# Attention scores on 64-row tiles, weight folds in another PSUM bank, filler products, and a new order of loads

**Trace summary.** The page is one execution under the profiler, slowest core; times in us unless marked ns, Lnnn a source line. Parts: engine busy times, 40 slices in busy tenths (PEclk is TensorE's granted clock), DMA queues, the critical chain, the costliest instruction groups (busy, mean ns, idle before and its releaser), DMA issues.

```text
span 438.8 us, 8776 instructions
## 1 busy us (share of the span) xinstructions
PE 382.5 (87%) x3245; PEld 271.0 (62%) x3245; DVE 272.6 (62%) x547; ACT 201.9 (46%) x329; POOL 173.4 (40%) x291
## 2 busy tenths in 40 slices
PE   0678789999999999999898999987799999499893
PEld 0624255444454545454455789976599999499892
DVE  6525594899999788974334879632455555275641
ACT  1010103664656656677775544433355655345430
POOL 8465401434426333434410077780024344135340
PEclk9999755998999999999999999996899999889998
DMA  3350140098400000000200016319214234223326
GB/s 75 130 139 4 25 126 22 24 271 290 131 1 1 1 1 2 2 1 1 97 0 1 1 56 212 103 49 210 85 23 63 45 62 77 61 25 38 39 24 240
DMA packets 30348, 30.26 MB, mean 69 GB/s; under 512 B 12089, under 2 KB 26831, under 8 KB 29752
## 3 DMA queue, kind: packets, MB, share of 16 engines
q1 hardware_dynamic: 24568, 23.45, 18.1%
q0 software_dynamic: 5472, 5.53, 7.9%
q10 hardware_dynamic: 272, 0.79, 0.5%
HBM read 14.55 MB, written 15.86 MB: 69 GB/s over the span
## 4 chain that ended last, share of the span: by engine, by line
PE 53%; DVE 14%; DMA 10%; issue 9%; POOL 6%; ACT 4%; SPq 2%; POOLq 1%; ACTq 0%; DVEq 0%
PE psT L990 13%; PE psV L907 7%; DVE maxp L1399 6%; POOL expert_rows L622 5%; PE psS L979 5%; PE psM L684 3%; DMA stream<-Yo,ids 3%; PE psT L880 3%; PE psM L671 3%; DMA raw<-in_L_ffn_We 3%; PE psM L792 2%; PE psT L840 2%; PE psS L927 2%; PE psT L846 2%; PE psS L880 1%
## 5 line engine op out<-in xcount | busy, mean ns | idle before, releaser
L609 POOL TENSOR_SCALAR_AFFINE_SELECT PQ<-PQ 128x256 f32<-128x256 f32 x128 | 51.4, 418 | 99.3 <-ACT PQ L1085 99.3
L990 PE MATMUL psT<-W,hs 128*128 128x256 f32 x528 | 78.2, 289 | 0.0
L990 PEld LDWEIGHTS psT<-W,hs 128*128 128x128 f32 x528 | 70.6, 195 | 0.6
L1399 DVE TENSOR_REDUCE maxp<-psT 128x8 f32<-128x1024 f32 x53 | 64.3, 1220 | 9.0 <-PE psT L846 8.7
L1085 ACT ACTIVATE PQ<-psT 128x1024 f32<-128x1024 f32 x64 | 54.9, 864 | 27.5 <-PE psT L880 27.1
L1140 ACT ACTIVATE h<-psS,b1e 128x256 f32<-128x256 f32 x88 | 41.5, 475 | 44.2 <-PE psS L979 43.1
L1536 DVE CAST hs<-h 128x512 fp32r<-128x512 f32 x44 | 18.8, 427 | 60.5 <-ACT h L1140 60.5
L907 PE MATMUL psV<-PQ,Vst 128*32 128x256 f32 (+3 forms) x512 | 48.4, 455 | 0.0
L648 POOL DMA_INDIRECT stream<-Yo,ids x22 | 38.8, 1765 | 12.0 <-POOL ids L644 8.6
L979 PE MATMUL psS<-Xt,W 102*128 102x256 f32 x176 | 36.2, 302 | 7.6 <-ACT Xt L1129 7.3
L719 PE MATMUL psT<-W,hl 128*128 128x256 f32 x128 | 38.6, 301 | 0.3 <-DVE LG L1464 0.3
(11 more groups left out here) (227 smaller groups left out, 675.3 us busy)
## 6 DMA issues: line engine op xcount, KB each, us to landing
raw<-in_L_ffn_We SPq DMA_DIRECT2D x8, 1024.0 KB, 10.4
expert_rows<-pad SPq DMA_DIRECT2D x6, 832.0 KB, 10.4
tile_rows<-expert_rows SPq DMA_DIRECT2D x11, 204.0 KB, 2.6
stream<-acc SPq DMA_DIRECT2D x3, 512.0 KB, 5.0
out<-stream SPq DMA_DIRECT2D x3, 512.0 KB, 6.2
W<-W SPq DMA_DIRECT2D x4, 272.0 KB
W<-flo SPq DMA_DIRECT2D x8, 136.0 KB
wqkv<-in_L_attn_w_qkv ACTq DMA_DIRECT2D x1, 768.0 KB, 5.2
```

What stands on the lines that cost most here:

```text
L609: nc.gpsimd.affine_select(out=d, in_=d, compare_op=ALU.is_ge, fill=0.0, base=0, pattern=[[0, 2], [1, P]], channel_multiplier=-1).then_inc( ...
L990: done = mm(o, hs[:, b, x, P * k:P * (k + 1)], W2[W2_OF[e]][:, w, b, :], start=(b == 0 and k == 0 and n == 0), stop=(b == EB - 1 and n == ...
L1399: v.tensor_reduce(dst, src, AX.X, ALU.max).then_inc(max_done, 1)
```

**Starting point.**

| | us |
|---|---|
| median of 3 runs | 442.03 |
| lowest, highest | 441.02, 445.44 |
| the profiled execution: its own time | 440.58 |
| its span in the profile | 438.8 |

**Task.**

```python
coeff = jax.nn.softmax(coeff_weight[x], axis=-1)          # 4 numbers for each token
bases = base_embed_weight + lang_bias
h = jnp.einsum('bsn,nd->bsd', coeff, bases) * 16 + lang_bias[2] * 0.1
q, k, v = jnp.split(layernorm(h) @ w_qkv, 3, axis=-1)     # 16 heads of 16
att = jnp.where(causal, jnp.einsum('bhqd,bhkd->bhqk', q, k) * 16 ** -0.5, -jnp.inf)
h = h + (softmax(att) @ v) @ w_proj
z = layernorm(h)
probs = softmax(gelu(z @ rW1 + rb1) @ rW2 + rb2)          # top 2 of 4 experts
h = h + sum_e weight_e * (gelu((z * chosen_e) @ We1[e] + be1[e]) @ We2[e] + be2[e])
```

**Modification.** Scores and masks use 64 rows of the array instead of 32, with four masked copies of the keys instead of two; a mask takes two products on each bank in place of four. Folds go into psV (before PV needs it, and again after the last PV) with their own semaphores, a second raw weight buffer and further tiles for the low part. Products of ones (`fill`) are put ahead of nine early steps. The copy of the base rows that the first products need is loaded from ScalarE's queue, w_proj is loaded before the token gather, and some stores, loads and the last spread move to other queues. The step numbers are new. Cut:

```diff
-AT = dict(BcT=-67.23, QKV=-58.14, ..., gather1=-50.1, ..., M=-14.62, McT=0.81, fold00=2.58, fold10=7.29, fold11=10.54, fold20=31.3, fold21=36.74, ...
+AT = dict(BcT=-66.85, QKV=-65.26, ..., gather1=-61.98, ..., M=-55.58, McT=-53.5, fold00=3.5, fold10=6.5, fold11=9, fold20=12, fold21=16.23, ...
...
+FILL = {('BcT',): 19, ('QKV',): 8, ('Arep',): 2, ('KT', 0): 8, ('QA', 0, 0): 8, ('S', 0, 0): 12, ('M',): 14,
+        ('McT',): 5, ('G',): 7}
+FILL_N = 2 * P
...
-MISC = (..., "M", "McT", "G2", "fold", "shift", ...
+MISC = (..., "M", "McT", "G2", "shift", ...
...
-    UK = [place(f"UK{i}", [P, 2, SEQ + P], F32R) for i in range(2)]
+    UK = [place(f"UK{i}", [P, 4, SEQ + P], F32R) for i in range(2)]
...
+flo_of = (flo_r, flo, flo_2, flo, flo)
...
+            raw1.append(place("raw1_1", [P, KD, HID], over=list(over_k)))
...
             def fold(item):
                 _, f, ch = item
+                if fold_before[item]:
+                    pe.wait_ge(fold_read, fold_before[item])
+                if fold_before[item] == folds_first:
+                    pe.wait_ge(zs_done, BATCH)
...
-                    pe.wait_ge(raw1_in, 16 * f)
-                    src = raw1
+                    pe.wait_ge(raw1_in[f - 1], 16)
+                    src = raw1[f == 2]
                 for k in range(KD):
-                    last = mm(psM[0:ZF, :], McT[:, k, :], src[:, k, 512 * ch:512 * (ch + 1)],
+                    last = mm(psV[0:ZF, :], McT[:, k, :], src[:, k, 512 * ch:512 * (ch + 1)],
                               start=(k == 0), stop=(k == KD - 1))
...
+            def fill(n):
+                for _ in range(n):
+                    mm(psT[:, 3, 0:FILL_N], ones_b[:, :], ones_b[:, :].rearrange("p (o c) -> p o c", o=1).broadcast_to(
+                        [P, FILL_N // P, P]), start=True, stop=True, skip_group_check=True)
...
             for item in order:
                 kind = item[0]
+                fill(FILL.get(item, 0))
...
-                    for n in range(4):
+                    rows_of_tile = lambda i: slice(64 * i, 64 * i + 64)
+                    for n in range(2):
                         for i in range(2):
-                            r = slice(32 * (2 * (k // 5) + i), 32 * (2 * (k // 5) + i) + 32)
+                            r = rows_of_tile(i)
...
-                            mm(ends[:, :, 32 * n:P], eye4[r, n, :],
-                               neg4[r, n:n + 1, 32 * n:P].broadcast_to([32, blocks, P - 32 * n]),
+                            mm(ends[:, :, 64 * n:P], eye2[r, n, :],
+                               neg2[r, n:n + 1, 64 * n:P].broadcast_to([64, blocks, P - 64 * n]),
                                start=(n == 0), stop=False, skip_group_check=True)
...
-                    for s in range(2):
+                    for s in range(4):
                         nc.gpsimd.tensor_scalar(UK[b % 2][:, s, 0:SEQ], KTs[:, :], side_mask[:, s:s + 1], 1.0,
                                                 ALU.mult, ALU.mult).then_inc(keys_ready, 1)
...
                 sp.dma_start(idx[:, :], x.rearrange("b (t p) -> p (b t)", p=P)).then_inc(idx_in, 16)
-                for p0 in (0, 4 * HEADS):
-                    sp.dma_start(raw_b[p0:p0 + NB, 0, :], base_w).then_inc(bases_in, 16)
...
+                load_bases(sp, 4 * HEADS, bases2_in)
+                sp.dma_start(wproj[:, :, :], w_proj.rearrange("(k p) n -> p k n", p=P)).then_inc(wproj_in, 16)
...
-            spread(0)
-            spread(1)
-            load_raw1(1)
-            spread(2)
+            spread(sp, 0)
+            spread(sp, 1)
             load_raw1(2)
+            spread(sp, 2)
             load_raw2(1)
...
+            load_bases(act, 0, bases_in)
             act.dma_start(wqkv[:, :, :], w_qkv.rearrange("(k p) n -> p k n", p=P)).then_inc(wqkv_in, 16)
```

More of the change, by code:

```diff
@@ L60 @@
 KB_AT = {0: (0, 512), 1: (512, 896), 2: (1024, 1280), 3: (896, 1024)}
[L66 to L73, removed]
@@ L74 @@
-AT1 = {('soft', 0): -61.24, ('mix', 0): -58.26, ('CT', 0): -57.16, ('H0', 0): -57.04, ('H1', 0): -56.97,
[L75 to L78, removed]
[7 rows of a table removed]
-       ('zab', 2): 106.85, ('ZA0', 2): 107.37, ('ZA1', 2): 116.67, ('soft', 3): -51.95, ('mix', 3): -34.27,
[4 rows of a table removed]
+AT = dict(BcT=-66.85, QKV=-65.26, Arep=-54.83, gather1=-61.98, gather2=25.02, gather3=-18.61, more_consts=-13.48,
+          M=-55.58, McT=-53.5, fold00=3.5, fold10=6.5, fold11=9, fold20=12, fold21=16.23, w20=50.94, soft=-45.98,
+          mix=-44.11, CT=-42.29, H0=-19.85, H1=-31.08, rstd=-25.83, keys=-21.91, KT=-23.79, variants=11.48,
+          QA0=-5.09, QA1=7.73, values=7.73, max=20.38, shift=23.99, T=26.0, PV=38.57, PVstep=2.1, Zs=78.89, ZT=61.52,
+          ZF=69.82, H20=54.86, H21=92.43, rstd2=86.65, zab=92.42, ZA0=127.41, ZA1=101.28, up=199.37, upc=9.03,
+          ups=2.17, logits=10.18, LT=13.52, ex=236.31, down=2.75, comb=2.67, route=3.91, FZ0=5.93, FZ1=10.16,
+          FZ2=17.39, FZ3=21.51, FZs=1.09, fold30=4.04, fold31=5.89, w21=70.91, w22=9.3, w2s=4.48, places=4.94)
@@ new lines @@
+AT1 = {('soft', 0): -61.24, ('mix', 0): -58.26, ('CT', 0): -57.16, ('H0', 0): -57.04, ('H1', 0): -56.97,
+       ('rstd', 0): -56.44, ('keys', 0): -54.6, ('KT', 0): -54.2, ('QA0', 0): -53.9, ('variants', 0): -51.45,
+       ('values', 0): 6.55, ('QA1', 0): 10.5, ('Zs', 0): 74.75, ('ZT', 0): 76.37, ('ZF', 0): 80.3, ('H20', 0): 85.85,
+       ('H21', 0): 89.87, ('rstd2', 0): 91.46, ('zab', 0): 94.33, ('ZA0', 0): 99.3, ('ZA1', 0): 105.24,
+       ('soft', 1): -32.94, ('CT', 1): -32.63, ('mix', 1): -31.95, ('rstd', 1): -30.46, ('H0', 1): -29.71,
[3 rows of a table added]
+       ('ZA1', 1): 113.15, ('soft', 2): -46.47, ('mix', 2): -35.16, ('CT', 2): -32.14, ('rstd', 2): -25.88,
[3 rows of a table added]
+       ('ZA0', 2): 107.37, ('ZA1', 2): 116.67, ('soft', 3): -50.71, ('mix', 3): -31.17, ('rstd', 3): -30.74,
[4 rows of a table added]
@@ L153, in step_order @@
     return [item for _, _, item in sorted(at)]
-MISC = ("BcT", "G", "QKV", "Arep", "KT", "QA", "M", "McT", "G2", "fold", "shift", "ZT", "ZF", "H2", "ZA",
+FILL = {('BcT',): 19, ('QKV',): 8, ('Arep',): 2, ('KT', 0): 8, ('QA', 0, 0): 8, ('S', 0, 0): 12, ('M',): 14,
+        ('McT',): 5, ('G',): 7}
+FILL_N = 2 * P
+MISC = ("BcT", "G", "QKV", "Arep", "KT", "QA", "M", "McT", "G2", "shift", "ZT", "ZF", "H2", "ZA",
         "LT", "FZ", "FH", "places")
@@ L166, in tower_kernel @@
     ring_at = {item: n for n, item in enumerate(ring)}
-    misc_at = {item: n for n, item in enumerate([i for i in order if i[0] in MISC] + list(LATE))}
+    misc_at = {item: n for n, item in enumerate(i for i in order if i[0] in MISC)}
     at = [(nc.sbuf_base + 31) // 32 * 32]
@@ L181, in tower_kernel @@
     ident = place("ident", [P, P])
-    eye4 = place("eye4", [P, 4, P], BF16)
-    neg4 = place("neg4", [P, 4, P], BF16)
+    eye2 = place("eye2", [P, 2, P], BF16)
+    neg2 = place("neg2", [P, 2, P], BF16)
     head_mask = place("head_mask", [P, UH])
     head_mask_q = place("head_mask_q", [P, UH])
-    side_mask = place("side_mask", [P, 2])
+    side_mask = place("side_mask", [P, 4])
+    head_mask_v = place("head_mask_v", [P, UH])
     lo_rows8 = place("lo_rows8", [P, UH])
@@ L204, in tower_kernel @@
     rows_b = place("rows_b", [P, 2, D])
+    wqkv_at = list(at)
     wqkv = place("wqkv", [P, KD, 3 * D])
+    flo_r = place("flo_r", [ZF, RHID], F32R, over=wqkv_at)
     wproj = place("wproj", [P, KD, D])
@@ L247, in tower_kernel @@
     ZAB = place("ZAB", [P, 2, NT * P], F32R)
-    raw1 = place("raw1", [P, KD, HID])
+    raw1 = [place("raw1", [P, KD, HID])]
     flo = place("flo", [ZF, HID], F32R)
@@ L258, in tower_kernel @@
     rb2b = place("rb2b", [P, E])
-    lo_at = [at[0] + EB * D * 4]
+    lo_at, w20_at = [at[0] + EB * D * 4], list(at)
     W2 = [place("W2_0", [P, 2, EB, D], F32R)]
@@ L275, in tower_kernel @@
     VBexp = place("VBexp", [P, 2, 2 * UH * NB])
-    M2c = place("M2c", [P, D])
-    rawr = place("rawr", [P, KD, RHID])
+    M2c = place("M2c", [P, D], over=[over_p[0]])
+    rawr = place("rawr", [P, KD, RHID], over=w20_at)
+    flo_2 = place("flo_2", [ZF, HID], F32R, over=w20_at)
+    flo_of = (flo_r, flo, flo_2, flo, flo)
     acc = [place(f"acc{i}", [P, TB, D], over=over_k) for i in range(2)]
@@ L280, in tower_kernel @@
         lo_at = [over_k[0] + EB * D * 4]
+        if e == 1:
+            raw1.append(place("raw1_1", [P, KD, HID], over=list(over_k)))
         raw2.insert(1, place(f"raw2_{e}", [P, EB, D], over=lo_at))
@@ L324, in tower_kernel @@
     idx_in, bases_in, wqkv_in, wproj_in = sem("idx_in"), sem("bases_in"), sem("wqkv_in"), sem("wproj_in")
-    rawr_in, raw1_in, small_in = sem("rawr_in"), sem("raw1_in"), sem("small_in")
+    rawr_in, small_in = sem("rawr_in"), sem("small_in")
+    raw1_in = [sem(f"raw1_in{e}") for e in range(E)]
     raw2_in = [sem(f"raw2_in{e}") for e in range(E)]
@@ L344, in tower_kernel @@
     hi_ready, lo_ready = sem("hi_ready"), sem("lo_ready")
```

(156 more changed lines are left out.)

**Predicted.** The prediction took TensorE's program order to set the attention stage's pace, VectorE's row maxima close behind. Gains of 11 us (folds), 4 (masks) and some 3 (head) made 18 us off 442: 424 us, range 410 to 436.

**Effect.** Faster: a run takes 8.2% less time than it did.

| | before | changed | ratio, 95% interval |
|---|---|---|---|
| median of 4 runs each, us | 443.56 | 407.65 | 0.9181 [0.9107, 0.9256] |
| span of the profiled execution, us | 438.8 | 405.7 | |

A forecast was written before the change was run, and what follows sets the result against it.

The forecast's parts named there:

- The first two units: Early attention stage: folds freed from one another's spreads and weight loads gain 11 of 13.5 us excess.
- 13.5 us of excess: First two attention units: 25.9 us each against 19.2 for the other six, an excess of about 13.5 us.
- the step that failed: Expert stage behind attention: it should only shift, with no gain of its own counted.
- The masks: Attention score groups: mask products fall from eight to four, with two fifths fewer columns, counted as 4 us.
- that cap: Attention stage: VectorE sat idle only 10.7 us for scores, which limits the mask gain to 4 us.
- The head: Before the first scores: early loads and a raised clock bring the first score some 3 us forward.
- The slow side: TensorE order: 83 fillers, up to 24.8 us, come after inputs are ready; clock stays low, 450 us; slower 0.07.

**Why the forecast missed: the experts did not only shift.**

**Main cause.** The change took two chains of DMA waits off the path. In the early attention stage, folding the router and expert weights no longer waits, weight by weight, for the spread and the load of the one before: with that load chain (and the old places of the folds in the order) put back, the kernel took 421.5 us instead of 407.7, a loss of 13.9 us by the medians and 15.3 by the ratios to the kernel before. In the expert stage, the last spread of folded weights no longer runs beside the sums of the first expert: with it put back on the sync queue, the kernel took 413.3 us, a loss of 5.7 us by the medians and 8.1 by the ratios. With both put back it took 427.7 us, 20.1 us more than the changed kernel in the same series, of some 36 us gained in all. No run put back the 64-row score tiles, the folds' own bank or the order of the early loads. Of the 33.1 us between the two profiles, 3.5 lie ahead of the first row maximum, 2.4 in the pace of the later attention units, 1.4 between these and the experts, and 4.2 in the first two expert tiles.

**The first two units: right cause, too small a size.** The forecast read from the chain that the first two units were held by a spread of 5.60 us and a load of 12.71 us, and counted 11 us. From the first maximum to the close of the second unit it was 51.8 us before and is 37.0 now: 14.8 us gained (39.0 and 12.8 in a second profile of the changed kernel). The forecast held back 2.5 of the 13.5 us of excess for the five folds, which still had to be done among the first scores. No such remainder shows: the two units now take 18.5 us each (19.5 in the second profile), where the later ones take 18.8. Part of the excess was the clock: a fold in the held stretch took 3.65 us at a granted 0.50, the next one on the chain, at a granted 1.00, 1.93.

**The experts: the step that failed.** "The expert stage behind it should only shift" put the gain there at nothing, though the diff moves the last spread to another queue. From the first to the last expert tile it was 101.6 us and is 90.4, 11.2 us less. The mark was in the chain of the kernel before: one scatter sum (an indirect DMA that adds a tile's rows to the output) that took 9.70 us to land where the median was 4.1, right behind the three DMAs of the last spread, which the sync queue issued from 367.6 to 370.0 us. ScalarE waited 5.5 us for that sum, TensorE waited for ScalarE up to 5.9 us, and the clock granted fell to 0.50, so that six products took 1.28 us instead of 0.72. With the spread alone put back, a sum took 9.52 us, the clock fell in the same way, and the expert tiles took 97.4 us: 7.0 of the 11.2 us come from this. The other 4.2 lie in the first two tiles, which took 25.3 us and now take 21.2. Their cause was not isolated; in the kernel before, a fold there shares its bank with the transposes of the next tile, and TensorE waited 2.8 us for low parts, against 0.9 now.

The Trainium skill, page DMA: Bandwidth & Descriptors, section Queues, rings and completion order, says that each DMA engine takes turns between the queues that have work for it, packet by packet. That agrees with a sum on one queue slowing while another queue spreads weights, 9.5 to 10.1 us against a median of 4.0, but no run shows the turns themselves. Whether the earlier moment or the other queue saved it was not tried.

**The masks: a little high.** The forecast counted 4 us, capped by the time in which VectorE sat idle for scores. Units three to eight went from 115.0 to 112.6 us, and with eight mask products instead of four they took 3.1 us more in one pair of profiles. So the gain stayed small, as that cap said.

**The head, and the fillers.** The forecast was 3 us to the first score; the first maximum came 3.5 us earlier, but between 26.6 and 31.5 us in profiles of kernels with the same steps ahead of it, so this term is as loose as it is small. The slow side, 83 fillers in the way and 450 us, did not come: without fillers the kernel took 411.8 us, so nothing shows that they cost time, and whether they save 5 us or nothing the intervals leave open.

**What to carry to other kernels.**

Price every stretch that a diff touches, also where it only moves a DMA to another queue or moment: look in the chain for one landing far above its group's median and for what else was issued in those microseconds. Where step n+1 loads only after step n has been stored, letting the loads run ahead can be worth the whole chain, here 13.9 to 15.3 us, including the slower clock behind its gaps. For a stretch that is freed of such a wait, count the whole excess over the steady pace, unless the trace shows what would be left of it; here 12.8 to 14.8 us went, of an excess read as 13.5.

**What the runs showed of the hardware.**

A granted clock of 1.00 early in the trace does not mean that products run at the higher level. In the kernel before, a fold of four products took 3.65 us where the granted clock was 0.50, and 1.93 us where it was 1.00. With the filler products left out of the changed kernel, the stretches from 27 to 33 us show a granted 1.00, yet the four products of a fold at 30.95 us took 3.40 us; with fillers the same fold took 1.88 us, also at 1.00. So by durations the first stood at 1.2 GHz for most of its length and the second at 2.4 GHz. The Trainium skill, page TensorE: Matmul & The Clock Gate, Part 1, says that the throttled level is the default and that activity releases it, and warns that the trace's records of the gate can be unreliable; the folds of 3.40 and 1.88 us, both under a granted 1.00, agree with both.

Fillers did not hold the clock either. In the changed kernel the granted clock fell to 0.50 at 9 us, behind a stretch from 6 to 9 us in which TensorE worked 1.76 of 3 us, and stayed there to 18 us though TensorE then worked without a gap. It fell again behind a stretch at 48 to 51 us in which TensorE worked 0.92 of 3 us (stretches of 3 us: length; busy us and count of PE, PEld, DVE, ACT, POOL; granted clock; DMA share; GB/s):

```profile
9.00:12.00 3.00, 3.00 (x18) 2.68 (x15) 1.27 (x4) 0.00 (x0) 2.12 (x3) 0.51 0.03 1
...
48.00:51.00 3.00, 0.92 (x8) 0.49 (x6) 2.92 (x9) 0.60 (x1) 0.00 (x0) 0.84 0.57 139
51.00:54.00 3.00, 2.47 (x13) 1.44 (x14) 2.65 (x5) 0.00 (x0) 0.00 (x0) 0.50 0.67 184
```
